# Two pairs of node blocks in flight, with double buffers, in the node stages of a four-layer graph network

### Which function is being tuned?

```python
# layer 0: two perceptrons over the nodes
h1 = relu(x @ W1a + b1a) @ W2a + b2a          # 32 -> 128 -> 32
h2 = relu(x @ W1b + b1b) @ W2b + b2b
...
# layer 3: graph attention, 8 heads of 32
xp = (x @ W_gat).reshape(n, H, C)
a_src = einsum('nhc,hc->nh', xp, att_src)     # scores
a_dst = einsum('nhc,hc->nh', xp, att_dst)
...
out = segment_sum(xp[src] * attn[..., None], dst)
h = layer_norm(out.mean(axis=1) + bias_gat + x, g1, be1)
ff = relu(h @ w1 + b1) @ w2 + b2              # one perceptron
return layer_norm(ff + h, g2, be2)
```

### What was edited?

Each of the three functions gets two of every buffer between the engines, in SBUF and in PSUM, and its loop goes over two pairs a trip, six trips, with the thirteenth pair after it. The counters start one higher, so that an engine may be one pair further ahead. In `mlp` and `l3_attend` the order on TensorE (and on ScalarE in `l3_attend`) changes too: the first step of pair n + 1 stands before the second step of pair n. The amounts of matmuls, activations and copies stay as they were.

```diff
 # in mlp
-        hid = [k.sb(f"{tag}_h{i}", [HID, CH * P], F32, ctx) for i in range(n)]
-        ph = [k.ps(f"{tag}_ph{i}", ctx) for i in range(n)]
-        po = [k.ps(f"{tag}_po{i}", ctx) for i in range(n)]
+        hid = [[k.sb(f"{tag}_h{i}_{h}", [HID, CH * P], F32, ctx) for h in range(2)] for i in range(n)]
+        ph = [[k.ps(f"{tag}_ph{i}_{h}", ctx) for h in range(2)] for i in range(n)]
+        po = [[k.ps(f"{tag}_po{i}_{h}", ctx) for h in range(2)] for i in range(n)]
...
+            def hidden(c, h, first):
+                if not first:
+                    for i in range(n):
+                        pe.wait_ge(relu_done[i], c)
+                        waited(pe, tick)
                 for i in range(n):
-                    pe.matmul(ph[i][:, 0:CH * P], w1[i][:], xT[:, bass.ds(c * (CH * P), CH * P)],
+                    pe.matmul(ph[i][h][:, 0:CH * P], w1[i][:], xT[:, bass.ds(c * (CH * P), CH * P)],
                               start=True, stop=True).then_inc(hid_done[i], 1)
+            def output(c, h):
                 for i in range(n):
-                    pe.wait_ge(relu_done[i], c + 1)
+                    pe.wait_ge(relu_done[i], c + 2)
                     pe.wait_ge(add_done[i], c + 1)
...
+            hidden(0, 0, True)
+            with pe.Fori(0, LAST // 2) as r:
+                for h in range(2):
+                    hidden(r * 2 + (h + 1), 1 - h, False)
+                    output(r * 2 + h, h)
+            output(LAST, 0)
 # in l3_scores
-        part = k.sb("l3s_part", [D, CH * P], F32, ctx)
+        part = [k.sb(f"l3s_part{h}", [D, CH * P], F32, ctx) for h in range(2)]
...
-        ps = k.ps("l3s_ps", ctx)
+        ps = [k.ps(f"l3s_ps{h}", ctx) for h in range(2)]
...
+            with pe.Fori(0, LAST // 2) as r:
+                for h in range(2):
+                    score(r * 2 + h, h)
+            score(LAST, 0)
 # in l3_attend
-        part = k.sb("l3a_part", [P, CH, HC], F32, ctx)
-        aT = k.sb("l3a_aT", [P, CH * 2, P], F32, ctx)
+        part = [k.sb(f"l3a_part{h}", [P, CH, HC], F32, ctx) for h in range(2)]
+        aT = [k.sb(f"l3a_aT{h}", [P, CH * 2, P], F32, ctx) for h in range(2)]
...
 # ScalarE
+            pick(0, 0)
+            with act.Fori(0, LAST // 2) as r:
+                for o in range(2):
+                    act.wait_ge(turned, r * 2 + (o + 1))
+                    pick(r * 2 + (o + 1), 1 - o)
+                    turn_copy(r * 2 + o, o)
+            turn_copy(LAST, 0)
...
 # TensorE
+            turn(0, 0)
+            with pe.Fori(0, LAST // 2) as r:
+                for o in range(2):
+                    pe.wait_ge(copied, r * 2 + (o + 1))
+                    turn(r * 2 + (o + 1), 1 - o)
+                    multiply(r * 2 + o, o)
+            multiply(LAST, 0)
```

More of the change, by code:

```diff
@@ L377, in mlp @@
         b2 = [k.sb(f"{tag}_b2_{i}", [P, D], F32, ctx) for i in range(n)]
-        hid = [k.sb(f"{tag}_h{i}", [HID, CH * P], F32, ctx) for i in range(n)]
-        ph = [k.ps(f"{tag}_ph{i}", ctx) for i in range(n)]
-        po = [k.ps(f"{tag}_po{i}", ctx) for i in range(n)]
+        hid = [[k.sb(f"{tag}_h{i}_{h}", [HID, CH * P], F32, ctx) for h in range(2)] for i in range(n)]
+        ph = [[k.ps(f"{tag}_ph{i}_{h}", ctx) for h in range(2)] for i in range(n)]
+        po = [[k.ps(f"{tag}_po{i}_{h}", ctx) for h in range(2)] for i in range(n)]
         block = ctx.enter_context(nc.Block())
+        LAST = NB // CH - 1
+        assert LAST % 2 == 0
+        tick = k.sem(f"{tag}_tick")
         n_loads = 4 * n + (xT_ap is None)
@@ L398, in _ @@
             for i in range(n):
-                pe.sem_inc(out_done[i], 1)
-            with pe.Fori(0, NB // CH) as c:
+                pe.sem_inc(out_done[i], 2)
+            def hidden(c, h, first):
[3 more added lines that the diff above has]
+                        waited(pe, tick)
                 for i in range(n):
-                    pe.matmul(ph[i][:, 0:CH * P], w1[i][:], xT[:, bass.ds(c * (CH * P), CH * P)],
+                    pe.matmul(ph[i][h][:, 0:CH * P], w1[i][:], xT[:, bass.ds(c * (CH * P), CH * P)],
                               start=True, stop=True).then_inc(hid_done[i], 1)
+            def output(c, h):
                 for i in range(n):
-                    pe.wait_ge(relu_done[i], c + 1)
+                    pe.wait_ge(relu_done[i], c + 2)
                     pe.wait_ge(add_done[i], c + 1)
                     for b in range(CH):
-                        mm = pe.matmul(po[i][:, b * D:(b + 1) * D], hid[i][:, b * P:(b + 1) * P], w2[i][:],
-                                       start=True, stop=True)
+                        mm = pe.matmul(po[i][h][:, b * D:(b + 1) * D], hid[i][h][:, b * P:(b + 1) * P],
+                                       w2[i][:], start=True, stop=True)
                     mm.then_inc(out_done[i], 1)
+            hidden(0, 0, True)
[4 more added lines that the diff above has]
+            output(LAST, 0)
         @block.scalar
@@ L414, in _, with relu @@
             act.wait_ge(loaded, 16 * n_loads)
-            with act.Fori(0, NB // CH) as c:
+            for i in range(n):
+                act.sem_inc(relu_done[i], 1)
+            def relu(c, h):
                 for i in range(n):
@@ L418, in _ @@
                     act.wait_ge(out_done[i], c + 1)
-                    act.activation(hid[i][:], ph[i][:, 0:CH * P], ACT.Relu, bias=b1[i][:, 0:1]).then_inc(relu_done[i], 1)
+                    act.activation(hid[i][h][:], ph[i][h][:, 0:CH * P], ACT.Relu,
+                                   bias=b1[i][:, 0:1]).then_inc(relu_done[i], 1)
+            with act.Fori(0, LAST // 2) as r:
+                for h in range(2):
+                    relu(r * 2 + h, h)
+            relu(LAST, 0)
         @block.vector
@@ L424, in _, with add @@
             for i in range(n):
-                dve.sem_inc(add_done[i], 1)
-            with dve.Fori(0, NB // CH) as c:
+                dve.sem_inc(add_done[i], 2)
+            def add(c, h):
                 for i in range(n):
-                    dve.wait_ge(out_done[i], c + 2)
+                    dve.wait_ge(out_done[i], c + 3)
                     dve.tensor_tensor(nets[i][4][:, bass.ds(c * CH, CH), :],
-                                      po[i][:, 0:CH * D].rearrange("p (b d) -> p b d", d=D),
+                                      po[i][h][:, 0:CH * D].rearrange("p (b d) -> p b d", d=D),
                                       over(b2[i][:].unsqueeze(1), [P, CH, D]), ALU.add).then_inc(add_done[i], 1)
+            with dve.Fori(0, LAST // 2) as r:
+                for h in range(2):
+                    add(r * 2 + h, h)
+            add(LAST, 0)
 def l0_tables(k, t, h2):
@@ L2155, in _, with store @@
             step(dve, dve.tensor_reduce(va[:], att[:], AX.X, ALU.add))
-            dve.sem_inc(copied, 1)
-            with dve.Fori(0, NB // CH) as c:
-                dve.wait_ge(mm_done, c + 2)
+            dve.sem_inc(copied, 2)
+            def store(c, h):
+                dve.wait_ge(mm_done, c + 3)
                 dve.tensor_copy(a_all[:, bass.ds(c * CH, CH), :],
-                                ps[:, 0:CH * 16].rearrange("p (b a) -> p b a", b=CH)).then_inc(copied, 1)
-            dve.wait_ge(copied, NB // CH + 1)
+                                ps[h][:, 0:CH * 16].rearrange("p (b a) -> p b a", b=CH)).then_inc(copied, 1)
+            with dve.Fori(0, LAST // 2) as r:
+                for h in range(2):
+                    store(r * 2 + h, h)
+            store(LAST, 0)
+            dve.wait_ge(copied, LAST + 3)
             step(dve, dve.tensor_copy(x_a[:, :, 0:D], t.x[:]))
@@ L2167, in _, with pick @@
         def _(act):
-            act.sem_inc(mm_done, 1)
-            with act.Fori(0, NB // CH) as c:
+            act.sem_inc(mm_done, 2)
+            def pick(c, h):
                 act.wait_ge(mm_done, c + 1)
-                act.copy(part[:], xT[:, bass.ds(c * (CH * P), CH * P)]).then_inc(picked, 1)
+                act.copy(part[h][:], xT[:, bass.ds(c * (CH * P), CH * P)]).then_inc(picked, 1)
+            with act.Fori(0, LAST // 2) as r:
+                for h in range(2):
+                    pick(r * 2 + h, h)
+            pick(LAST, 0)
         @block.tensor
@@ L2175, in _, with score @@
             pe.wait_ge(dve_step, 2)
-            with pe.Fori(0, NB // CH) as c:
+            def score(c, h):
                 pe.wait_ge(copied, c + 1)
@@ L2179, in _ @@
                 for b in range(CH):
-                    mm = pe.matmul(ps[:, b * 16:(b + 1) * 16], part[:, b * P:(b + 1) * P],
+                    mm = pe.matmul(ps[h][:, b * 16:(b + 1) * 16], part[h][:, b * P:(b + 1) * P],
                                    va[:].rearrange("d s h -> d (s h)"), start=True, stop=True)
                 mm.then_inc(mm_done, 1)
+            with pe.Fori(0, LAST // 2) as r:
+                for h in range(2):
+                    score(r * 2 + h, h)
+            score(LAST, 0)
 def l3_max_general(k, t, ctx):
@@ L3113, in l3_attend @@
```

(57 more changed lines are left out.)

### Where does the old version spend its time?

One profiled execution on the slowest core, in us unless ns is written; L12 is line 12 of the kernel. 1 busy time (PEld: TensorE's weight loads), 2 busy tenths in 40 slices (PEclk: granted clock), 3 DMA queues, 4 the chain that ended last, 5 costly groups with the idle time before them and its releaser, 6 DMA issues. The chain is left out here.

```text
span 3580.6 us, 94162 instructions
## 1 busy us (share of the span) xinstructions
PE 2316.8 (65%) x31556; PEld 1777.7 (50%) x31556; DVE 2614.4 (73%) x4979; ACT 1270.2 (35%) x3255; POOL 2150.0 (60%) x2075
## 2 busy tenths in 40 slices
PE   2687888888806888888888298883233333288644
PEld 1577777777703444444444298882122222177532
DVE  2499999999837999999998398993344444389632
ACT  0366666666603444444444022221222222011011
POOL 0188888888816777777777288881677777211100
PEclk9999999999957787777877599995555555599855
DMA  3344444444441111111112654552211111344400
GB/s 50 91 66 69 64 66 69 62 68 69 61 66 35 25 27 26 25 29 25 25 28 22 68 87 74 81 83 25 31 23 24 23 23 24 72 84 83 103 0 5
DMA packets 388292, 177.26 MB, mean 50 GB/s; under 512 B 306451, under 2 KB 342259, under 8 KB 388214
## 3 DMA queue, kind: packets, MB, share of 16 engines
q0 software_dynamic: 127376, 49.28, 16.6%
q1 hardware_dynamic: 260870, 127.47, 15.9%
HBM read 135.34 MB, written 41.24 MB: 49 GB/s over the span
## 5 line engine op out<-in xcount | busy, mean ns | idle before, releaser
L739 POOL DMA_INDIRECT l_src<-w_rows_s,w_to x416 | 699.4, 1681 | 161.7 <-issue 119.1
L753 DVE TENSOR_SCALAR w_oh<-w_row_s,node_id 128x1024 bf16<-128x1024 f16 x1325 | 565.5, 493 | 12.2 <-DMA w_emb<-in_embU 11.8
L1676 PE MATMUL w_pg<-w_wa,w_featT 64*128 64x384 f32 x1680 | 480.5, 677 | 121.5 <-DVE w_prod L1543 118.7
L886 PE MATMUL w_p_g<-h2p,w_oh 128*128 128x96 bf16 x10600 | 490.3, 207 | 104.9 <-DVE w_oh L753 104.9
L2611 POOL DMA_INDIRECT n_xg<-t_x,n_idx x432 | 407.7, 944 | 224.1 <-issue 125.8
L886 PEld LDWEIGHTS w_p_g<-h2p,w_oh 128*128 128x128 bf16 x10600 | 465.8, 99 | 137.2 <-DVE w_oh L753 120.4
L1429 POOL DMA_INDIRECT w_xg<-t_x,w_idx x432 | 417.3, 966 | 163.6 <-issue 153.8
L1543 DVE TENSOR_TENSOR w_prod<-w_pg,hid 128x768 f32<-128x768 f32 x416 | 394.6, 948 | 25.1 <-PE w_pg L1676 25.1
L1971 POOL DMA_INDIRECT l_src<-w_rows,w_to x156 | 343.2, 2200 | 85.3 <-issue 42.5
L1552 DVE TENSOR_REDUCE w_out<-w_prod 128x48 f32<-128x768 f32 x416 | 383.5, 942 | 0.0
L1676 PEld LDWEIGHTS w_pg<-w_wa,w_featT 64*128 64x128 f32 x1680 | 171.1, 238 | 294.7 <-DVE w_prod L1543 251.4
(11 more groups left out here) (322 smaller groups left out, 4164.5 us busy)
## 6 DMA issues: line engine op xcount, KB each, us to landing
w_row_s<-src_row SPq DMA_DIRECT2D x108, 256.0 KB
w_row_d<-dst_rel SPq DMA_DIRECT2D x108, 256.0 KB
w_row<-dst_rel SPq DMA_DIRECT2D x108, 256.0 KB
w_feat<-in_edge_feat SPq DMA_DIRECT2D x54, 128.0 KB
w_xg<-t_x,w_idx POOLq DMA_INDIRECT x432, 2.4
n_xg<-t_x,n_idx POOLq DMA_INDIRECT x432
l_dst<-w_rows POOLq DMA_DIRECT2D x52, 132.0 KB, 3.4
l_src<-w_rows_s,w_to POOLq DMA_INDIRECT x416
```

The source lines that it names most:

```text
L739: pool.indirect_dma_start(out=t.l0_src[n][:], out_offset=bass.IndirectOffsetOnAxis(ap=to[b][:, u:u + 1], axis=0), in_=rows_s[b][:, u, :], ...
L753: ins_ = dve.tensor_scalar(oh[c][:, j, :], row_s[b][:], t.node_id[:, c * BC + j:c * BC + j + 1], None, ALU.is_equal)
L886: mm = pe.matmul(p_g[b][:, u, :], oh[c][:, j, u * P:(u + 1) * P], t.h2p[:, c * BC + j].rearrange("p a d -> p (a d)"), start=False, stop=False)
L1676: pe.matmul(p_g[u % 2][:, h, 0:HALF], x[r:r + 64], wa[r:r + 64].rearrange("k m w c -> k (m w c)"), start=True, stop=True).then_inc(g_done, 1)
```

### How long did it take before?

| what | value |
|---|---|
| median of three runs | 3583.92 us |
| profiled execution, its own time | 3582.23 us |
| its span | 3580.6 us |
| TensorE busy | 2316.8 us (65%) |
| VectorE busy | 2614.4 us (73%) |
| ScalarE busy | 1270.2 us (35%) |
| GpSimd busy | 2150.0 us (60%) |
| layer 0 perceptrons | 66 to 120 us of the span, granted clock 1.00 |
| layer 3 scores | within 2480 to 2520 us, granted clock 0.50 |
| layer 3 products after the sums | within 3427 to 3490 us, granted clock 0.50 |
| layer 3 perceptron | within 3518 to 3556 us, granted clock 0.50 |

### What was predicted before the run?

Hand-overs around the engine ring were taken to bound each changed stage, a trip shrinking to TensorE's own work. Savings of 20, 8.5, 11 and 2.5 us sum to 42, less 1 to 2, giving 3543 us, range 3532 to 3558.

### Faster or slower?

Run time went down by 1.2%.

| | before | after |
|---|---|---|
| median of three runs | 3583.92 us (3579.2 to 3585.41) | 3536.87 us (3534.88 to 3542.17) |
| profiled execution, its own time | 3582.23 us | 3534.88 us |
| its span | 3580.6 us | 3533.2 us |

The ratio is 0.9877, 95% interval 0.9856 to 0.9898. By the medians 47 us are gone; a kernel of 3543 us, so 41 us, had been forecast: 42 us from the trips, less 1 to 2 us for added instructions.

A forecast was written before the change was run, and what follows sets the result against it.

The forecast's parts named there:

- 42 us from the trips: All four changed stages: savings of 20 us (products after the sums), 8.5 (scores), 11 (last perceptron) and 2.5 (first perceptron).
- back to back, the trip of the products after the sums is about 2.8 us: Products after the sums: trip falls from 4.52 to about 2.8 us, saving 1.7 x 12 = 20 us.
- The scores were sized: Scores: a pair takes 1.68 us, TensorE alone needs about 0.97; saving 0.7 x 12 = 8.5 us.
- The terms for the perceptrons: Way over ScalarE hidden: last perceptron 0.93 x 12 = 11 us, first perceptron 0.2 x 12 = 2.5 us.
- the allowance: Whole change: 1 to 2 us taken off the saving for added TensorE semaphore instructions and straight code.
- The feared loss of clock: First edge stage: granted clock falls from about 0.9 to 0.8, kernel about 3602 us; held unlikely, slower given 0.02.
- One argument of the prediction: Clock loss held unlikely because fp32 products had the same durations at granted clocks of 1.00 and 0.50.

### Why was the prediction nearly right, and which terms were off?

**What made the kernel faster.** TensorE no longer waits for ScalarE and VectorE to hand a pair over before it starts on the next. The main part is the products after the sums: with one set of buffers a trip took 4.51 us, of which TensorE stood still for 0.81 us ahead of the turns (its transposes) and 0.68 us ahead of the products; with the change it takes 2.45 us with no idle time, and the stage falls from 58.7 to 33.1 us. That is 0.57 us a trip more than the two idle times: each group now also starts under the last matmul of the one ahead of it. With this stage alone changed the stage saved the same 25.6 us, and the kernel fell from 3578.6 to 3556.3 us (22 us, interval 19 to 32). The scores gave 9.7 us and the last perceptron 8.7 us; with both perceptrons put back as they were the last one was 9.0 us longer, and the kernel took 3543.2 us. Nothing was given back: these stages lie between barriers, and what they lost was lost by the kernel, as the prediction said.

**The step "back to back, the trip of the products after the sums is about 2.8 us" was too high.** It measured 2.45, so 25.6 us were gone and not 20. The 2.8 does not follow from the figures beside it: a spacing of 0.22 us times twelve matmuls is 2.64, and 1.12 + 1.91 less one overlap of 0.4 is 2.63. Nothing has to be added for the junctions: with 128 x 128 on both sides the weight loads of the products start 0.9 us after those of the turns, and the next turns' 1.56 us after those of the products, which is 0.22 and 0.195 us a matmul straight across the junction. The length printed for a group of matmuls ends in the 0.40 us of the last one, and the next group starts without waiting for that end. The scores were sized a little high for the same reason: 0.85 us a pair and not 0.97.

**"Buffers" is only half of that gain.** With all buffers double and ScalarE in its new order, but TensorE still turning a pair and then multiplying the same pair, the trip was 3.50 us and the stage 13.3 us longer than with the whole change. That much hides ScalarE's first copy (1.0 us a trip), and putting the next pair's turns ahead of this pair's products hides the second copy (another 1.05 us a trip). The prediction had both in one term.

**The terms for the perceptrons were too high: the gap ahead of the output products was read as a wait for ScalarE.** The prediction took the time from the start of the hidden products to that of the output products, less the time in which the hidden products stream their columns, as hand-over time: 0.93 us a trip in the last perceptron and about 0.26 in the first, of which it counted on 0.2. The last one gave 0.63 (trip 2.77 to 2.15 us) and the first one nothing (3.85 us in both kernels; the 0.5 us over the stage comes at its start). What is left is TensorE's own: the hidden products contract over 32 rows and the output products over 128, and between the two kinds the first weight load starts about 0.3 us after the streaming would end. With the hidden products padded to 128 rows with zeros, and every wait and the order kept, the gap ahead of the weight loads vanished and the trip of the last perceptron fell from 2.15 to 1.71 us (the kernel took 3519.3 us, but in it the clock of the first perceptron changed as well, as told below). In the scores, all over 32 rows, there is no such gap either. The Trainium skill says in TensorEngine Tiling (Array Packing), section Key Properties, that a change of tiling mode drains the engine. This case's traces agree: going between matmuls over 32 rows and over 128 cost 0.44 us a trip for both directions together in the last perceptron, and the new kind's first weight load came only 0.07 us before the printed end of the old kind's last matmul (3492.68 against 3491.53 + 1.22); with 128 rows on both sides it came 0.63 us before it (3471.60 against 3471.03 + 1.20). That the padding costs TensorE nothing fits the durations as well: in the first perceptron before, weight loads of 32 x 128 and of 128 x 128 fp32 had medians of 332 and 333 ns; TensorE: Matmul & The Clock Gate, section LDWEIGHTS, of the Trainium skill says that the rows don't matter for it.

The trace of the kernel before could have told this. A relu and the weight load put down to it, first perceptron, then last:

```profile
88.61 0.47 ACT L419 ACTIVATE l0m_h<-l0m_ph,l0m_b 128x256 f32<-128x256 f32 x1 [2.52 <-PE l0m_ph L402]
89.35 1.78 PEld L408 LDWEIGHTS l0m_po<-l0m_w,l0m_h 128*128 128x128 f32 x8 [0.65 <-ACT l0m_h L419]
...
3533.74 0.47 ACT L419 ACTIVATE l3f_h<-l3f_ph,l3f_b 128x256 f32<-128x256 f32 x1 [2.30 <-PE l3f_ph L402]
3534.26 0.93 PEld L408 LDWEIGHTS l3f_po<-l3f_w,l3f_h 128*128 128x128 f32 x4 [1.28 <-ACT l3f_h L419]
```

The first perceptron's relu ran from 88.61 to 89.08 us and the output's weight load began at 89.35, 0.27 us after; in the last perceptron the load began 0.05 us after the relu's end. A releaser that was done 0.27 us earlier, where another stage needs 0.05, is not what the engine waited for.

**That the sum came so close is partly luck: the errors lie on both sides.** Too little for the products after the sums and the scores (5.6 and 1.2 us), too much for the perceptrons (2.3 and 2.0 us), and 2.9 us outside the changed stages that nobody had counted: 47 against 42 before the allowance. That allowance, 1 to 2 us for semaphore instructions and straight code, was not needed: no changed stage got longer by them.

**The feared loss of clock did not come.** The prediction's strongest reason for a slower kernel was that a denser first perceptron would cost the first edge stage its clock. The perceptron had hardly become denser, so the change itself was no test of it. The granted clock from 143 to 980 us of the span was 1.00 before (not about 0.9), and 1.00 after; the edge work between the perceptron and the scores took 2369.0 us before and 2367.4 after. In the kernel with padded rows, whose first perceptron really was denser, it took 2370.0 us, far from the 60 us feared.

**One argument of the prediction was unsound, though it did no harm.** It noted that fp32 products take as long at a granted clock of 1.00 as at 0.50. Weight loads of 333 ns and matmuls of 401 ns stand in both stretches, so the first perceptron, for which the profile shows 1.00, ran as slowly as the stretches shown at 0.50. The first edge stage of the same trace, at 1.00 too, has 128 x 128 fp32 loads of 192 ns. In the kernel with padded rows eight of the same loads took 1.80 us in the first trip and 1.08 us from the second on, under the same 1.00. So fp32 products do follow the clock, and the figure shown for the start of the span didn't describe it.

### What carries over to other kernels?

When engines pass one item around a ring, a second buffer hides only those hand-overs that come before an engine's first step on the item; a hand-over between two steps of the same engine goes away only when the next item's first step is placed between them. Size such a gain from the starts of weight loads, back to back, and not from the printed lengths of matmul groups. And before a gap is booked as a wait, compare the end of the named releaser with the start of what it released: between ScalarE and TensorE it was 0.05 us where the wait was real (0.12 us in the scores, where TensorE waits for two engines), and 0.27 us where something else held it.

### What did the runs show of the hardware?

- Alternating matmuls over 32 rows and over 128 rows cost 0.44 us a trip (2.15 against 1.71 us) in the last perceptron, though neither side waited for another engine. Padding with zero rows to 128 took it away. Matmuls over 32 rows alone (the scores) had no such gap.
- In the one trace with the padded rows TensorE went to its higher level, 2.4 GHz, some 5 us after the first perceptron began (weight loads of 192 ns instead of 333), and the stage took 93.4 - 69.3 = 24.1 us instead of 48.4. With 32 rows the loads stayed at 333 ns, the lower level, 1.2 GHz, for all of the 48 us, in all five other traces. In the last perceptron, padded the same way, weight loads stayed at a median of 333 ns and the granted clock at 0.50, and so they did in the products after the sums, which are over 128 rows and without a gap for some 32 us. So the padding is not enough by itself, and what makes the difference between these stages wasn't tried.
